# Sums of squares spread over all eight 64x32 tiles of TensorE, with a new order of the engines' programs

**Trace summary.** One profiled execution on the slowest core, in us unless ns is written; L12 is line 12 of the kernel. 1 busy time (PEld: TensorE's weight loads), 2 busy tenths in 40 slices (PEclk: granted clock), 3 DMA queues, 4 the chain that ended last, 5 costly groups with the idle time before them and its releaser, 6 DMA issues.

```text
span 2097.2 us, 80865 instructions
## 1 busy us (share of the span) xinstructions
PE 1865.5 (89%) x35624; PEld 965.2 (46%) x35624; DVE 1601.3 (76%) x2523; ACT 1410.1 (67%) x2530; POOL 1085.1 (52%) x314
## 2 busy tenths in 40 slices
PE   1667868878999999999999999989999999999986
PEld 0111112135555554555554555545555555555553
DVE  5756648168888898788887898879888888889873
ACT  0032535667777777788786887768877778778772
POOL 3000000067675765667574856666665757576640
PEclk7577779799999999999999999999999999999998
DMA  4333030000000000010000100000000000000001
GB/s 88 56 83 61 13 59 6 2 16 4 3 18 18 11 6 13 4 33 9 8 13 3 34 8 8 13 4 19 23 8 13 4 18 18 13 3 13 3 3 61
DMA packets 27774, 41.51 MB, mean 20 GB/s; under 512 B 2505, under 2 KB 24392, under 8 KB 26568
## 3 DMA queue, kind: packets, MB, share of 16 engines
q1 hardware_dynamic: 26584, 31.14, 5.9%
q10 hardware_dynamic: 816, 4.92, 1.5%
HBM read 30.61 MB, written 5.24 MB: 17 GB/s over the span
## 4 chain that ended last, share of the span: by engine, by line
PE 74%; issue 21%; DVE 2%; ACT 1%; POOL 1%; DMA 0%; SPq 0%; POOLq 0%; ACTq 0%; DVEq 0%
PE Y L308 45%; PE X L308 28%; POOL big L1430 1%; ACT big L904 0%; ACT big L805 0%; DVE rstd L1057 0%; DVE big L1233 0%; DVE big L1242 0%; DMA big<-x 0%; PE Y L314 0%; ACT big L889 0%; PE X L796 0%; DMA scored_out<-rot_sb 0%; DVE big L1100 0%; DVE rot_sb L1098 0%
## 5 line engine op out<-in xcount | busy, mean ns | idle before, releaser
L1438 POOL TENSOR_TENSOR big<-big,rot_sb 128x2048 f32<-128x2048 f32 x96 | 438.7, 4570 | 551.4 <-ACT big L805 551.4
L308 PE MATMUL X<-big 64*32 64x64 f32 (+3 forms) x24900 | 514.2, 220 | 102.8 <-DMA big<-mrows 41.8
L308 PEld LDWEIGHTS X<-big 64*32 64x32 f32 (+2 forms) x24900 | 393.8, 120 | 331.0 <-issue 225.2
L904 ACT ACTIVATE big<-big,negb,rn 128x64 f32<-128x64 f32 x1536 | 523.8, 432 | 3.7 <-DVE negb L1211 3.4
L805 ACT ACTIVATE big<-Y 128x1024 f32<-128x1024 f32 (+1 forms) x352 | 307.6, 884 | 204.5 <-PE Y L308 168.0
L1447 POOL TENSOR_TENSOR big<-big 128x2048 f32<-128x2048 f32 x96 | 435.1, 4557 | 0.0
L308 PE MATMUL Y<-xs,slab 128*128 128x512 f32 x768 | 390.2, 632 | 21.0 <-issue 18.0
L1233 DVE TENSOR_TENSOR big<-Y,rot_sb 128x1024 f32<-128x1024 f32 x192 | 234.5, 1221 | 40.1 <-ACT big L805 39.9
L1242 DVE STREAM_SHUFFLE big<-big 128x2048 f32<-128x2048 f32 x96 | 249.5, 2598 | 0.0
L848 ACT ACTIVATE big<-X 128x1024 f32<-128x1024 f32 x128 | 128.5, 1023 | 169.7 <-PE X L308 168.9
L308 PE MATMUL Y<-slab,xs 128*32 128x128 f32 x6144 | 202.5, 276 | 27.4 <-issue 19.4
(11 more groups left out here) (107 smaller groups left out, 1860.1 us busy)
## 6 DMA issues: line engine op xcount, KB each, us to landing
slab<-qkv SPq DMA_DIRECT2D x12, 768.0 KB, 4.4
big<-piece_scratch SPq DMA_DIRECT2D x36, 128.0 KB
big<-piece_scratch ACTq DMA_DIRECT2D x12, 384.0 KB
piece_scratch<-rot_sb SPq DMA_DIRECT2D x8, 384.0 KB, 2.5
w_sb<-w SPq DMA_DIRECT2D x6, 341.0 KB
wo_sb<-wo SPq DMA_DIRECT2D x12, 128.0 KB, 2.1
wo_sb<-wo SPq DMA_DIRECT2D x24, 64.0 KB, 2.3
big<-x SPq DMA_DIRECT2D x4, 256.0 KB, 3.6
```

Source lines behind the costliest of these rows:

```text
L308: return pe.matmul(o, l, r, start=start, stop=stop, **k)
L904: n = act.activation(seg, seg, ACT.Exp, bias=negb[:, p, w:w + 1], scale=rn[:, par, p, w:w + 1])
L1438: pool.tensor_tensor((uq, uk)[t].rearrange("p (b t) -> p b t", b=B), (qE, kE)[t].rearrange("p (b t) -> p b t", b=B), rot_sb[:, 2 * t + 1:2 ...
```

**Timings so far.**

| what | value |
|---|---|
| time, median of 3 | 2101.67 us (2097.66 to 2108.49) |
| profiled execution, its own time | 2099.04 us |
| its span | 2097.2 us |
| mean granted TensorE clock | 0.941 |
| busy: TensorE / VectorE / ScalarE / GpSimd | 1865.5 / 1601.3 / 1410.1 / 1085.1 us |
| chain that ended last | PE 74%, issue 21%, VectorE 2% |

**Computes.**

```python
for i in range(DEPTH):                                # 6 layers
    x = attn_layer(shift_tokens(x), Wqkv[i], q_scale[i], k_scale[i], Wo[i]) + x
    x = ffn_layer(shift_tokens(x), ln_g[i], ln_b[i], W1[i], b1[i], W2[i], b2[i]) + x

def attn_layer(x, Wqkv, qs, ksc, Wo):                 # 16 heads of 64
    q, k, v = split(x @ Wqkv)
    q = l2norm(q) * qs                                # t / max(norm(t), 1e-12)
    k = l2norm(k) * ksc
    q, k = rotary(q), rotary(k)
    out = local_attention(q, k, v)                    # windows of 32, looks one window back, scale 8
    return out @ Wo
```

**Modification.**

`norms` on TensorE gives each of the two chunks a bank of its own and writes head `hh` of chunk `p` to the quadrant `hh ^ p`, so that its 16 matmuls go to eight tiles of 64 rows x 32 columns, not to four. The output moves from a bank of `Y` to two banks of `X`. The scores and values of the second chunk take the traded quadrants too, and so the halves of `wo` are no longer traded as they are loaded. VectorE transposes 1024 columns at once and takes two first steps (one per chunk), as three-operand instructions with the constants in columns; its scratch moves from `Y` to on-chip memory. A norm has 12 linked steps instead of 11. The calls of all engines are put in a new order.

```diff
-        sumcols = ((512, 545, 544, 543), (513, 512, 545, 544))
+        sumcols = ((512, 545), (513, 512))
-        ss_t = sb("ss_t", [128, NW, 32])
+        ss_t = sb("ss_t", [128, 2, NW, 32])
+        def heads_v(par, pp, hh):
+            a = slab[:, par, pp, 2, 64 * hh:64 * hh + 64]
+            return bass.AP(a.tensor, a.offset, [list(a.ap[0]), [2 * 3 * 128 + 64 - 128 * hh, 2], [1, 64]])
-        LINKS = 2 + 3 * NEWTON
+        LINKS = 3 + 3 * NEWTON
             # out_weights
-                sp.dma_start(wo_sb[:, par, 0:2], wo[ds(row, 2)].rearrange("k p c -> p k c")).then_inc(ld_wo[par], 16)
-                for a in (0, 64):
-                    sp.dma_start(wo_sb[a:a + 64, par, 2:4],
-                                 wo[ds(row + 2, 2), 64 - a:128 - a].rearrange("k p c -> p k c")).then_inc(ld_wo[par], 16)
+                sp.dma_start(wo_sb[:, par], wo[ds(row, 4)].rearrange("k p c -> p k c")).then_inc(ld_wo[par], 16)
             # value
-                                   xs[:, b, W * w:W * w + W], slab[:, par, pp::2, 2, 64 * hh:64 * hh + 64])
+                                   xs[:, b, W * w:W * w + W], heads_v(par, pp, hh))
             # TensorE
-            def norms(i):
+            def norms(i, out):
                 for t in range(2):
                     need(pe, sq_ok[t], 2 * i + 2)
                 stand(pe)
                 for t in range(2):
-                    for p in range(2):
-                        for pp in range(2):
-                            for hh in range(2):
-                                r, c = slice(64 * hh, 64 * hh + 64), sumcols[hh][2 * t + p]
-                                o = 1024 * p + 512 * pp
-                                n = mm(bank(Y, 1)[64 * pp + 32 * hh:64 * pp + 32 * hh + 32], const_sb[r, c:c + 32],
-                                       (sqq, sqk)[t][r, o:o + 512], start=t + p == 0, stop=t + p == 2)
+                    for pp in range(2):
+                        for hh in range(2):
+                            for p in range(2):
+                                r, c = slice(64 * hh, 64 * hh + 64), sumcols[hh][t]
+                                z, o = 64 * pp + 32 * (hh ^ p), 1024 * p + 512 * pp
+                                n = mm(out[z:z + 32, 512 * p:512 * p + 512], const_sb[r, c:c + 32],
+                                       (sqq, sqk)[t][r, o:o + 512], start=t == 0, stop=t == 1)
                 n.then_inc(ss_mm, 1)
             # scores
-                            r, q = slice(64 * hh, 64 * hh + 64), 64 * pp + 32 * hh
+                            r, q = slice(64 * hh, 64 * hh + 64), 64 * pp + 32 * (hh ^ p)
             # TensorE's quarter, the sums
-                    need(pe, v_ev[0], Q.item(0, 1) + 1)
-                    norms(Q.item(0, 1))
+                    norms(Q.item(0, 1), bank(X, 0, 2))
...
+                if Q.on(0):
+                    need(pe, ss_tr, Q.item(0, 1) + 1)
                     masks(0)
...
-                    need(pe, v_ev[0], Q.item(1, 0) + 1)
-                    norms(Q.item(1, 0))
+                    if Q.on(0):
+                        need(pe, o_ev[1], Q.item(0, 0) + 1)
+                    norms(Q.item(1, 0), bank(X, 2, 2))
             # VectorE
-            def norms_read(i):
+            def norms_read(i, src):
                 need(v, ss_mm, i + 1)
-                v.transpose(ss_t[:].rearrange("p w c -> p (w c)"), bank(Y, 1)).then_inc(ss_tr, 1)
+                v.transpose(ss_t[:].rearrange("p h w c -> p (h w c)"), src).then_inc(ss_tr, 1)
-                a, t, r = Y[:, 512:576], Y[:, 576:640], rn[:, par].rearrange("p c w -> p (c w)")
-                link(v.tensor_scalar(a.rearrange("p (c w) -> p c w", c=4), ss_t[:, :, 0:4].rearrange("p w c -> p c w"),
-                                     1e-24, 0.125, ALU.max, ALU.mult), rs, base)
-                inverse_root(r, a, t, rs, base)
+                a, t, r = ss_q, ss_r, rn[:, par].rearrange("p c w -> p (c w)")
+                for p in range(2):
+                    link(v.scalar_tensor_tensor(a.rearrange("p (t h w) -> p t h w", t=2, h=2)[:, :, p, :],
+                                                ss_t[:, p, :, 0:2].rearrange("p w t -> p t w"), 1e-24,
+                                                eighth.unsqueeze(2).broadcast_to([128, 2, NW]), ALU.max, ALU.mult), rs, base)
+                inverse_root(r, a, t, rs, base, magic.broadcast_to([128, 4 * NW]))
```

More of the change, by code:

```diff
@@ L101, in gated_stack_kernel @@
         pieces = rot_sb[:].rearrange("p a t -> p (a t)")[:, 0:1536].bitcast(bf16).rearrange("p (a c t) -> p a c t", a=2, c=3)
-        latA = [sb(f"latA{k}", [64, 512]) for k in range(2)]
+        latA = [sb("latA", [64, 512]), ss_t[0:64, 1].rearrange("p w c -> p (w c)")]
         mx0 = sb("mx0", [128, H, 4])
@@ L106, in gated_stack_kernel @@
         mrows = sb("mrows", [48, 512], bf16)
+        ss_q, ss_r = mx0[:].rearrange("p h q -> p (h q)"), mneg[:].rearrange("p q h -> p (q h)")
         st6 = sb("st6", [128, NT, 6])
+        eighth, magic = st6[:, 0, 0:1], st6[:, 0, 1:2]
         mv = sb("mv", [128, NT, 2])
@@ L110, in gated_stack_kernel @@
         varq, rstd_sb = (hid[:, n, 0:128].rearrange("p (w c) -> p w c", c=32) for n in (1, 2))
-        rawT, rq0 = ss_t, var0
+        rawT, rq0 = ss_t[:, 0], var0
         vec0_sb = sb("vec0_sb", [128, 4])
@@ L132, in gated_stack_kernel @@
         ld_x, ld_k, ld_c, ld_w0 = [sem(f"ld_x{q}") for q in range(4)], sem("ld_k"), sem("ld_c"), sem("ld_w0")
-        init_v, init_p = sem("init_v"), sem("init_p")
+        init_v, init_p, consts = sem("init_v"), sem("init_p"), sem("consts")
         i_var, i_rstd, i_xn, i_tr, i_xT = (sem(n) for n in ("i_var", "i_rstd", "i_xn", "i_tr", "i_xT"))
@@ L534, in out_project @@
                 if layer is not None:
-                    need(pe, ld_wo[par], 48 * layer + 48)
+                    need(pe, ld_wo[par], 16 * layer + 16)
                 for p in range(2):
@@ L580, in quarter @@
                 if Q.on(0):
[L581 to L586, removed]
+                    need(pe, q_cos[1], Q.item(0, 1) + 1)
+                    key(1, Q.batch(0), 1)
                     if Q.on(-2):
                         need(pe, t_ok, Q.part(-2) + 1)
-                    elif Q.on(-1):
-                        need(pe, o_ev[1], Q.item(-1, 0) + 1)
+                    else:
+                        need(pe, ss_tr, Q.item(0, 0) + 1)
                     masks(1)
-                    need(pe, q_cos[1], Q.item(0, 1) + 1)
-                    key(1, Q.batch(0), 1)
                     scores(Q.item(0, 0), 0, 1)
@@ L635, in quarter @@
                     need(pe, k_cos[0], Q.item(0, 1) + 1)
+                    value(1, Q.batch(0), 2)
+                    need(pe, k_cos[0], Q.item(0, 1) + 1)
                     value(1, Q.batch(0), 0)
-                    need(pe, k_cos[0], Q.item(0, 1) + 1)
-                    value(1, Q.batch(0), 2)
                 if Q.on(-2):
+                    if Q.on(0):
+                        need(pe, v_ev[1], Q.item(0, 1) + 1)
+                    else:
+                        need(pe, vr, VSTEPS * Q.part(-2) + VSTEPS)
                     if Q.on(0):
@@ L647, in quarter @@
                         need(pe, v_ev[1], Q.item(-2, 1) + 1)
[L648 to L651, removed]
                     hidden(Q.part(-2), 2, bank(Y, 2, 2))
-                if Q.on(0):
-                    need(pe, v_ev[0], Q.item(0, 1) + 1)
-                    norms(Q.item(0, 1))
-                if Q.on(-2):
                     if Q.on(-1):
@@ L661, in quarter @@
                     hidden(Q.part(-2), 1, bank(X, 2, 2))
[L662 to L667, removed]
                 if Q.on(0):
@@ L674, in quarter @@
                         need(pe, nb_ok[0], Q.item(0, 0) + 1)
+                    norms(Q.item(0, 1), bank(X, 0, 2))
+                if Q.on(-1):
+                    if Q.on(0):
+                        need(pe, v_ev[2], Q.item(0, 1) + 1)
+                    else:
+                        need(pe, y_add, Q.item(-1, 0) + 1)
+                    out_project(Q.item(-1, 1), 1, bank(Y, 0), Q.depth(-1) if Q.batch(-1) == 0 else None)
+                if Q.on(-2):
+                    need(pe, h_ok[1], Q.part(-2) + 1)
+                    down(Q.part(-2), bank(X, 3))
+                if Q.on(0):
+                    need(pe, ss_tr, Q.item(0, 1) + 1)
                     masks(0)
@@ L681, in quarter @@
                     query(0, Q.batch(1), 1, Q.part(1), Q.depth(1) if Q.batch(1) == 0 else None)
-                if Q.on(-2):
-                    need(pe, h_ok[1], Q.part(-2) + 1)
-                    down(Q.part(-2), bank(X, 3))
                 if Q.on(0):
@@ L692, in quarter @@
                     if Q.on(0):
-                        need(pe, rs, LINKS * Q.item(0, 1) + LINKS)
+                        need(pe, v_ev[0], Q.item(0, 1) + 1)
                     query(0, Q.batch(1), 0)
+                    need(pe, q_cos[1], Q.item(1, 0) + 1)
+                    key(0, Q.batch(1), 1)
```

(162 more changed lines are left out.)

**Estimate beforehand.** TensorE was taken to bound the layer stack. 83 us off TensorE less 15 us for lost slack and later handing on of X's banks gave 68 us: 2034 us, range 2008 to 2080 us.

**Outcome.** The edit hardly moved the run time (+0.47%).

The changed kernel takes 2111.06 us (median of 12 runs, 2101.88 to 2119.76) against 2099.32 us for the kernel before in the same comparison. The ratio is 1.0047, with a 95% interval of 1.0031 to 1.0063: slower by half a per cent, where 3% faster had been forecast.

A forecast was written before the change was run, and what follows sets the result against it.

The forecast's parts named there:

- TensorE's gain: Sums of squares on TensorE: eight tiles need four rounds, 1.7 us, not eight, about 3.5 us; 83 us off over 48 sums.
- The rival forecast: Sums on TensorE: eight tiles pass only four at a time, longer transposes add 48 x 0.5 us; about 2125 us; slower 0.07.
- The longer transpose: VectorE's transpose in the norms reads 1024 columns instead of 512: 1.24 us for 0.72 us, so 0.5 us more each.
- The three-operand forms little: VectorE's steps in the norms: the three-operand forms were to cost little; no figure was given.
- The term of 37 us for VectorE: VectorE's added work in the norms: 0.5 us per transpose and about 0.27 us per extra link, 48 x 0.77 = 37 us.
- VectorE's busy share in the stack: VectorE in the layer stack: busy about 1144 of some 1280 us, 89%, which still fits.
- The give-back through waits: Layer stack: less VectorE slack to catch its waits, and X's banks handed on later; 15 us taken off the gain.

**Why the prediction was wrong.**

It was wrong in direction: 2034 us was forecast, 2008 to 2080 us, and 2111 us was measured.

**The main cause.** The new first steps of the norms take both tensor inputs, the transposed sums and a constant spread out from a column, from on-chip memory. Such a step stood whenever it started beside a GpSimd instruction that reads there, until that one ended, and GpSimd works 52% of the span. The 96 steps took 107.3 us, where 48 single steps with immediate constants had taken 12.3 us: 95 us more on VectorE. With nothing changed but these steps back to one input and immediate constants, and the scratch in PSUM, the same kernel (the mended kernel from here on) took 2045.8 us, 2.7% faster than the kernel before, and no first step took over 0.221 us. With only the scratch moved and the two inputs kept it took 2115.3 us. So the two inputs turned a gain of 55 us into a loss of about 12.

One thing stays open. In every held step the second input was a spread-out column; no run has two full tensors from on-chip memory beside a GpSimd instruction that reads there, so these runs do not say whether the spreading matters.

**TensorE's gain: right.** The forecast took 83 us off TensorE by running eight 64x32 tiles at once, four rounds of passes instead of eight. A set of sums went from 3.57 to 1.88 us, and the busy time of all 48 fell by 78 us. The rival forecast, that only four would pass at a time, did not come true.

**The longer transpose: right.** Reading 1024 columns instead of 512 was to cost 0.5 us more each; it took 1.25 us for 0.72 us.

**"The three-operand forms little": this is the step that failed.** The forecast put the new form of the steps at nothing and priced the added first step as one more link, about 0.27 us. It measured 1.118 us for each of the 96 first steps, and taking it back, with the scratch in PSUM either way, was worth 69.5 us of the kernel's time. I took the duration of a link and not what it touched. The kernel before gave no row for the new case: its links with two tensors beside GpSimd, the 0.232 us steps `Y<-Y,rn`, have one of them in PSUM. The term of 37 us for VectorE should have been about 105 us: 95 for the first steps and 25.5 for the transposes, less 15 in instructions that ran a little shorter. Moving the scratch out of PSUM did not hold the first steps, as the 2115.3 us with the scratch back show. Where the kernel before got the three-operand steps and their scratch in on-chip memory and nothing else, though, the link behind the first step, which reads the scratch, was held too, 16 times for 1.82 us, and the kernel took 2109.2 us against 2101.1 us.

**How it reached the end.** VectorE's busy share in the stack was forecast as 89%, in 1280 us. It became 89% (1195.85 of 1350 us) with waits for GpSimd counted inside, and the stretch did not shrink. In order behind the standing steps come ten links, the add of the attention output and the spread of the key norms. The next query projection waits for that add: 36.8 us of TensorE's time between 700 and 2050 us, in 20 waits, of which the kernel before had none.

The granted clock of TensorE fell as well. Here is the stretch from 450 to 700 us (busy us and count by engine, then the granted clock as a share of 2.4 GHz) in the kernel before, the changed kernel, and the one with the first steps mended:

```profile
450.00:700.00 250.00, 235.12 (x5433) 135.04 (x5435) 214.34 (x332) 196.33 (x376) 173.86 (x48) 1.00 0.04 10
450.00:700.00 250.00, 223.16 (x5372) 133.62 (x5372) 232.09 (x311) 186.88 (x354) 167.10 (x46) 0.95 0.03 9
450.00:700.00 250.00, 231.76 (x5568) 137.67 (x5569) 221.43 (x339) 197.99 (x379) 178.23 (x49) 0.98 0.04 11
```

Over the whole span TensorE is busy 1818.9 us in the changed kernel and 1796.1 us in the mended one, with the same 35624 matmuls. So of the 66.6 us between the two spans some 23 us are matmuls that took longer (the query and key projections above all, 0.650 us in the mean against 0.626 us), and some 44 us are idle time.

**The give-back through waits: too small, but minor.** 15 us were taken for less slack and for the shared banks. With the steps mended, 55 us of the 78 came out, so some 23 us went. When the sums were issued twice in the mended kernel, its time rose by 53.7 us for 75 us of TensorE's work, so much the same share is lost whichever way TensorE's work changes. Which waits take it no run here shows. The rival explanation, that the new order and the longer hold on `X`'s banks ate the gain, is refuted as main cause: with all of it in place the mended kernel gains 2.7%.

The Trainium skill, SBUF — State Buffer, section "SBUF: two separate sides", describes an exclusive lock: a VectorE instruction with two SBUF inputs and a GpSimd instruction that reads SBUF share a port (SBUF is the on-chip memory), and the second to start "fully blocks". The traces agree: a 32-column step took up to 4.419 us beside a GpSimd instruction of 4.50 us, and ended 0.05 us after it. By the same page, section "Who interferes with whom", an instruction with at most one SBUF input, outside the two-port modes, does not contend; this agrees with the mended steps, at most 0.221 us while GpSimd ran.

No run had the first step as a tensor-scalar instruction that both reads and writes on-chip memory, but the start of every kernel here has one such instruction, of 16 columns. In the changed kernel:

```profile
9.74 6.92 POOL L1429 MEMSET big<- 32x8192 bf16 x1
9.75 6.95 DVE L1063 TENSOR_SCALAR rstd<-var 128x16 int32<-128x16 int32 x1
16.72 0.52 POOL L1429 MEMSET ss_t<- 32x512 f32 x1
...
16.94 0.18 DVE L1068 SCALAR_TENSOR_TENSOR var0t<-var0t,rstd 128x16 f32<-128x16 f32 x1
```

It stood for GpSimd's whole fill of memory, 6.95 us, and so it did, to 0.01 us, in the five other traces (in the one with the sums issued twice it was the tensor-scalar instruction just ahead of it). The three-operand step at 16.94 us has two inputs in on-chip memory and runs inside a fill, which reads nothing; it takes 0.18 us. So an immediate in place of the second tensor need not be enough: the mended steps also write to PSUM, and that part was not tried by itself.

**What to carry to other kernels.**

Where GpSimd is busy, look at where each tensor input of a VectorE instruction lies before its form or its scratch is changed: one input in PSUM, or an immediate instead of a broadcast column with the result in PSUM, kept 0.2 us steps at 0.2 us. In the profile a wait of this kind shows as busy time; the sign is one shape with a maximum many times its minimum, so ask for the spread and not the mean. And short steps in a linked chain are a bad place for it: in 25 of the 48 pairs the first step had waited out a 4.5 us instruction of GpSimd, and the second then met the 1.9 us one that GpSimd had started in between.

**What the runs showed of the hardware.**

How long a held step stands goes by GpSimd's instruction: 32 columns that need 0.19 us alone stood 4.42 us. Two held steps in a row can lose twice, as GpSimd starts its next instruction between them (in the changed kernel at 1047.81 us, between two steps at 1046.86 and 1047.96 us). A constant column, spread out, was enough as the second tensor: 62 of 96 steps were held with it and none without it. A tensor-scalar instruction that reads and writes on-chip memory stood 6.95 us beside a GpSimd fill that only writes, where a three-operand step on two inputs took 0.18 us inside such a fill. And eight 64x32 f32 tiles over 512 columns passed 32 matmul passes in 1.88 us, where four tiles took 3.57 us, although two row groups write the same partitions, in different banks.
